# A two-layer transformer kernel on eight cores: opening reordered, last group's sums on VectorE, last expert by tiles

## Chip, cores and metric

The kernel runs on all 8 cores of one Trainium2 chip, as one launch. The metric is device time in microseconds, that of the slowest core. Each core has TensorE (PE, matrix products and transpositions through the identity), VectorE (DVE), ScalarE (ACT, activation functions), GpSimd (POOL) and SyncE (SP, which here issues every DMA). The engines run their own instruction queues in order and wait for one another through semaphores.

## The reference, cut to what matters

Input is `x` (2 x 1024 tokens, 128 wide). Two layers, each with an attention and a feed-forward part that read the same normalised input:

```
xn = layernorm(x)
x  = x + attn0(xn) + ffn0(xn)
xn = layernorm(x)
x  = x + attn1(xn) + ffn1(xn)
```

- `attn0` normalises `xn` again (`n1`), forms q, k (unit length, rotary), gates them with cumulative sums over time, softmax attention with one head, then an MLP.
- `ffn0` is a gated network: `silu(xn W1) * (xn W2)`, two Gelu layers of 512, and a projection. `W1` and `W2` are the gate weights.
- `attn1` is a depthwise convolution over tokens, then attention with 16 heads of 8.
- `ffn1` is attention with 16 heads of 8, a layernorm, a router that takes 2 of 8 experts for each token, all 8 experts computed and weighted by the gates, and a last layernorm:

```
for e in range(8): acc += gate[:, e] * (gelu(out1 @ We1[e] + be1[e]) @ We2[e] + be2[e])
return layernorm(out1 + acc)        # scaled by ln2_g, shifted by ln2_b
```

## The kernel before

Four cores share one batch entry of 1024 tokens. Each of them computes layer 0 whole (keys and values need all tokens), and of layer 1 the keys of all and the queries, experts and output of its own 256 tokens, two tiles of 128. All arithmetic is float32, but for the score products of layer 1, whose float32 operands are taken apart into bfloat16 parts. A float32 product of TensorE shows as two instructions.

**Opening.** SP's queue issues, in this order: both halves of `x`, the constants, `cols` (per-partition columns such as biases and scales), `wfz` (the gate weights, 512 KB), `w0`, `rot`, the two larger parts of `wf`, the rows, `w1`. VectorE normalises `x` in two blocks of 512 tokens (`stats`, a root on ScalarE, `first_norm`), then takes statistics of both blocks of `xn`, and normalises each again into `n1` (L399 to L403). TensorE, after warming products on zeros, transposes block 0 of `xn`, runs five more warming products and the units of `FIRST` (L79: gate units 0 and 1 of block 0, each a product with `W1` and one with `W2`), and only then transposes block 1 (L860 to L867). After that it transposes both blocks of `n1` and goes through `EARLY`: gate units 2 and 3, `qk`, `vw`, the gates, `v`, and so on. ScalarE copies each transposed block of `xn` out of PSUM and takes the root of a block of `n1` behind each copy (L1267 to L1270), then does the Silu of the gate units (L1272).

GpSimd waits for both blocks of `n1` (L1482), then makes bfloat16 constants, four picked identities and two memsets (`kslot`, `qslot`), and only behind these takes `nrm` and `rn` (L1504, L1505), the inverse lengths of q and k, from ScalarE's sums of squares (L1284). With `rn` ScalarE scales q and k, goes on to the gate exponentials, and VectorE to the scans; the first scores of TensorE wait for their result.

The units' PSUM banks are handed out in turn over banks 2 to 7 by `unit_banks` (L91): each gate unit takes two, so unit 3 takes the two of unit 0 and waits for VectorE's product of it.

**Last attention group.** Layer 1 goes through 8 groups of heads in 8 steps each; `sums` accumulates a group's output in bank 7 and ScalarE's `keep(g)` copies it to `o_st`. For the last group this copy stands behind the four Gelus of expert 0 (L1470). TensorE does both halves of `up(1)`, `down(0)`, then `gather(1)`, which needs all copies of the layer's groups, then `up(2)`, `down(1)` and so on (L1199 to L1209). `down(e)` puts both tiles of expert e into one PSUM bank and announces them together.

**End.** VectorE adds expert after expert to `acc` (L748). After the last it takes statistics of both tiles, GpSimd forms the inverse root (`inverse_root`, L1497 and L1498, an addition and a power), VectorE subtracts and scales (L754), multiplies by `ln2_g` (L755), adds to `x1_own`, which holds the rest of the result (L756), and SP stores both tiles with one DMA of 128 KB.

Of the kernel before, what the change touches and what calls it, by code (L numbers as in the profile page):

```python
# [74 lines left out]
def parts(kind, n, first=0, end=FC):  # L75
    return [(kind, n, k) for k in range(first, end)]


FIRST = parts("z", 0, 0, 2)  # L79
EARLY = (parts("z", 0, 2, 4) + [("qk", 0, 0), ("vw", 0, 0)] + [(kind, n, 0) for n in range(2) for kind in ("gate", "clock", "p")]  # L80
# [77 lines left out]
NDMA = dict(x0=1, x1=1, cst=1, rot=1, cols=1, rows=len(ROWS), w0=1, wfz=1, wfh1=1, wfh2=1, w1=1, sel_k=1, sel_q=1, we1=2, we2=2,  # L158
# [32 lines left out]
def build(nc, t, out):  # L191
    ctx = ExitStack()
    with ctx:
        def sb(name, shape, dt=F32):
            return ctx.enter_context(nc.sbuf_tensor(name, shape, dt))
# [4 lines left out]
        def flat(a):  # L200
# [49 lines left out]
        eps0 = sb("eps0", [P, 1])[:, :]  # L250

# [60 lines left out]
            "bias_psum acc_ready up_ready up_done down_ready down_kept f_var f_rs ao_ready out_ready").split()}  # L312
# [6 lines left out]
        def tiled(a):  # L319
            return a.rearrange("p (j d) -> p j d", d=D)  # L320
# [44 lines left out]
        def _(dve):  # L365
# [372 lines left out]
            for e in range(EXP):  # L738
                if e == 1:
                    heads_out(1)  # L740
                if e == 3:
                    dve.wait_ge(S["ao_ready"], 1)
                    dve.wait_ge(S["x1_own_ready"], 1)
                    link(v.tensor_tensor(x1_own, x1_own, ps[:, 6, 0:OWN], ALU.add))
                    link(v.tensor_tensor(tiled(x1_own), tiled(x1_own), rep("l2b", OT), ALU.add))
                dve.wait_ge(S["down_ready"], e + 1)
                for j in range(OT):
                    ins = v.scalar_tensor_tensor(out=acc_of(j), in0=ps[:, 4 + e % 2, tile(j)],  # L748
                                                 scalar=gates[:, j, e:e + 1], in1=acc_of(j), op0=ALU.mult, op1=ALU.add)
# [10 lines left out]
        def _(pe):  # L760
# [29 lines left out]
            def unit(kind, n, k=0):  # L790
# [37 lines left out]
                elif kind == "z":  # L828
                    pe.wait_ge(landed["wfz"], 16)
# [30 lines left out]
            for s in range(2):  # L860
                pe.wait_ge(S["xn_ready"], s + 1)
                turn(s, lambda j: xn_tok[:, tile(s * BT + j)]).then_inc(S["xn_t_psum"], 1)
                if s == 0:
                    for _ in range(WARM_LATER):
                        mm(ps[:, 7, :], zeros[:, 0:P], zeros, start=True, stop=True)
                    for u in FIRST:
                        unit(*u)  # L867
# [320 lines left out]
            def down(e):  # L1188
                pe.wait_ge(S["up_done"], FC * (e + 1))
                if e >= 2:  # L1190
                    pe.wait_ge(S["down_kept"], e - 1)
                for j in range(OT):
                    for fc in range(FC):
                        at = (e * FC + fc) * D
                        ins = mm(ps[:, 4 + e % 2, tile(j)], qk[:, e % 2, fc * OWN + j * P:fc * OWN + (j + 1) * P],  # L1195
                                 we2[:, at:at + D], start=fc == 0, stop=fc == FC - 1)
                ins.then_inc(S["down_ready"], 1)

            for half in range(2):  # L1199
                up(1, half)  # L1200
# [12 lines left out]
        def _(act):  # L1213
# [53 lines left out]
            for s in range(2):  # L1267
# [195 lines left out]
            for e in range(EXP):  # L1463
# [6 lines left out]
                if e == 0:  # L1470
                    keep(ALL_G - 1)
# [3 lines left out]
        def _(pool):  # L1475
# [5 lines left out]
            g.memset(half[:, :], -0.5).then_inc(S["consts"], 1)  # L1481
            pool.wait_ge(S["n1_ready"], 2)  # L1482
# [74 lines left out]
            inverse_root(0, "f_var", 1, EPS1, "f_rs", OT)  # L1557
# [3 lines left out]
        def _(sp):  # L1561
# [8 lines left out]
            load("cols", cols[:, :], t["cols"])  # L1570
# [3 lines left out]
            load_ffn("wfz", 0, WF["h1"])  # L1574
# [49 lines left out]
            for g in range(ALL_G):  # L1624
# [16 lines left out]
                elif g == 3:  # L1641
                    load_conv(2)
                    load_conv(3)
            sp.wait_ge(S["out_ready"], 1)
            sp.dma_start(out.rearrange("(n p) d -> p n d", p=P), x1_own.rearrange("p (n d) -> p n d", d=D)
                         ).then_inc(stored, 16)
            sp.wait_ge(stored, 16)
# [78 lines left out]
```

## Time and profile before

| what | value |
|---|---|
| runs | 326.8, 327.76, 327.79 us; median 327.76 |
| profiled execution | 327.01 us |
| its spans, cores 0 to 7 | 324.0, 324.2, 323.4, 322.5, 324.1, 325.2, 324.5, 322.6 us |
| mean granted TensorE clock of the cores | 0.990 to 0.997 |
| busy, slowest core (5) | TensorE 291.3 us (90%), weight loads 163.6 (50%), VectorE 194.1 (60%), ScalarE 199.9 (61%), GpSimd 45.3 (14%) |
| chain that ended last | TensorE 57%, VectorE 18%, ScalarE 14%, GpSimd 3%, DMA 2% |

The page is that of core 5. Its chain of waits is followed back from the last instruction to whatever released each step, so an engine's share there is the time in which the end waited for it; its busy time is not. The time of a run is 1.8 us more than the span of its slowest core, which runs from the first to the last instruction.

### The profile page before, as it was taken

How to read it: one execution, taken by the hardware profiler on the slowest of the kernel's cores; microseconds unless marked ns; L12 is line 12 of the kernel's file. 1: busy time of each engine (PE TensorE's matmuls, PEld its weight loads, DVE VectorE, ACT ScalarE, POOL GpSimd, SP SyncE). 2: the span in 40 equal slices, each digit the busy share in tenths (PEclk: the TensorE clock that was granted, in tenths of full speed). 3: DMA queues.
4: the chain of work that ended last, by engine and by line, in shares of the span. 5: the costliest groups of instructions: out<-in, count | busy, mean ns of one | idle time of the engine just before them, and what ended most of it. 6: DMA issues, size and time to landing. Idle time of an engine off the chain costs nothing.

```text
span 325.2 us, 4781 instructions; the slowest of 8 cores (322.5 to 325.2 us)
## 1 busy us (share of the span) xinstructions
PE 291.3 (90%) x1768; PEld 163.6 (50%) x1768; DVE 194.1 (60%) x355; ACT 199.9 (61%) x370; POOL 45.3 (14%) x84
## 2 busy tenths in 40 slices
PE   7689978978899999898978899999999999989991
PEld 2355443535445554785642445543434444448991
DVE  4659695896905401264358686688888994504214
ACT  2278995694336457216671865667778799984440
POOL 0083011000003204034020620001101102000001
PEclk9999999999999999999997999999999999999998
DMA  6987011000000200008000063000100000000000
GB/s 145 330 231 127 3 27 70 0 0 2 0 0 8 91 0 0 3 5 256 0 0 0 3 188 105 13 13 8 15 11 2 2 1 3 0 2 1 2 0 16
DMA packets 10951, 13.67 MB, mean 42 GB/s; under 512 B 5160, under 2 KB 7728, under 8 KB 10544
## 3 DMA queue, kind: packets, MB, share of 16 engines
q1 hardware_dynamic: 10928, 13.37, 15.5%
q8 instruction: 14, 0.23, 0.3%
q14 instruction: 9, 0.07, 0.1%
HBM read 12.86 MB, written 0.46 MB: 41 GB/s over the span
## 4 chain that ended last, share of the span: by engine, by line
PE 57%; DVE 18%; ACT 14%; issue 3%; POOL 3%; DMA 2%; SPq 1%; POOLq 0%; ACTq 0%; DVEq 0%
PE ps L779 9%; PE ps L1039 7%; PE ps L1061 6%; PE ps L1075 6%; ACT qk L1433 5%; PE ps L1195 4%; DVE neg_m L626 4%; PE ps L1144 4%; PE ps L786 3%; DMA wf<-in_wf 2%; PE ps L849 2%; PE ps L916 2%; PE ps L887 2%; DVE big L508 2%; DVE big L495 2%
## 5 line engine op out<-in xcount | busy, mean ns | idle before, releaser
L626 DVE TENSOR_REDUCE neg_m<-ps 128x1 f32<-128x1024 f32 x64 | 75.9, 1221 | 17.6 <-PE ps L1039 17.4
L1433 ACT ACTIVATE qk<-ps 128x512 f32<-128x512 f32 (+1 forms) x128 | 73.1, 600 | 17.5 <-PE ps L1061 17.0
L779 PE MATMUL ps<-we,wf 128*128 128x512 f32 x128 | 57.7, 596 | 2.1 <-ACT we L1244 2.1
L779 PEld LDWEIGHTS ps<-we,wf 128*128 128x128 f32 x128 | 23.3, 190 | 28.0 <-issue 27.1
L1061 PE MATMUL ps<-qslot,kslot 128*128 128x256 bf16 x128 | 24.4, 275 | 0.9 <-issue 0.9
L1061 PE MATMUL ps<-qk,kslot 128*128 128x256 bf16 x128 | 23.0, 275 | 0.4
L1039 PE MATMUL ps<-kslot,qslot 128*128 128x512 bf16 x64 | 19.7, 400 | 3.0 <-DVE neg_m L626 1.6
L1468 ACT ACTIVATE qk<-ps,cols 128x256 f32<-128x256 f32 x32 | 13.0, 477 | 12.4 <-PE ps L1144 12.4
L1075 PE MATMUL ps<-qk,wf 128*32 128x256 f32 x256 | 20.5, 391 | 0.0
L1061 PEld LDWEIGHTS ps<-qslot,kslot 128*128 128x128 bf16 x128 | 10.2, 97 | 20.2 <-ACT qk L1433 8.4
L1039 PE MATMUL ps<-kslot,qk 128*128 128x512 bf16 x64 | 19.1, 380 | 1.2 <-DVE neg_m L626 1.1
L748 DVE SCALAR_TENSOR_TENSOR stage<-ps,gates,stage 128x128 f32<-128x128 f32 x16 | 4.9, 346 | 24.2 <-PE ps L1195 24.2
L772 PE MATMUL ps<-big,wf 128*128 128x512 f32 x32 | 15.0, 602 | 3.2 <-DMA wf<-in_wf 1.6
L1497 POOL TENSOR_SCALAR sd<-mv 128x4 f32<-128x4 f32 (+1 forms) x5 | 1.9, 371 | 115.2 <-DVE mv L374 115.1
L1377 ACT ACTIVATE kslot<-ps,cst 128x512 bf16<-128x512 f32 x16 | 10.7, 685 | 9.8 <-PE ps L962 9.7
L538 DVE TENSOR_REDUCE nm<-ps 128x1 f32<-128x128 f32 (+7 forms) x8 | 6.1, 758 | 17.2 <-PE ps L889 17.2
L1144 PE MATMUL ps<-stage_t,we 128*128 128x256 f32 x64 | 16.2, 389 | 0.0
L1195 PE MATMUL ps<-we,qk 128*128 128x128 f32 x128 | 15.5, 276 | 0.7 <-ACT qk L1468 0.7
L1195 PEld LDWEIGHTS ps<-we,qk 128*128 128x128 f32 x128 | 15.2, 192 | 1.3 <-ACT qk L1468 1.1
L1061 PEld LDWEIGHTS ps<-qk,kslot 128*128 128x128 bf16 x128 | 9.7, 98 | 10.6 <-ACT qk L1433 5.1
L1336 ACT ACTIVATE qk<-ps,nm 128x128 f32<-128x128 f32 (+7 forms) x8 | 5.9, 741 | 13.3 <-DVE nm L538 13.3
L962 PE MATMUL ps<-big,we 128*128 128x512 bf16 x48 | 13.0, 396 | 1.0 <-ACT qslot L1383 0.6
(235 smaller groups left out, 478.6 us busy)
## 6 DMA issues: line engine op xcount, KB each, us to landing
we<-in_L_ffn_We SPq DMA_DIRECT2D x2, 1024.0 KB, 7.7
wf<-in_wf SPq DMA_DIRECT2D x1, 1280.0 KB, 18.3
rot<-in_rot SPq DMA_DIRECT2D x1, 1024.0 KB, 12.6
wf<-in_wf SPq DMA_DIRECT2D x1, 1024.0 KB, 14.8
w<-in_w SPq DMA_DIRECT2D x1, 960.0 KB, 9.9
we<-in_sel_k SPq DMA_DIRECT2D x1, 768.0 KB, 4.5
we<-in_sel_q SPq DMA_DIRECT2D x1, 768.0 KB, 4.6
w<-in_w SPq DMA_DIRECT2D x1, 580.0 KB, 19.9
```

Of the source, the lines that this page charges most:

```text
L626: v.tensor_reduce(neg_m[:, g % 2, at:at + 1], pair, AX.X, ALU.max, negate=True).then_inc(S["ring_free"], 1)
L772: ins = mm(ps[:, b, :], wf[:, WF[w] + fc * P:WF[w] + (fc + 1) * P], xn_t[:, blk(n)], start=True, stop=True)
L779: ins = mm(ps[:, bank, :], wf[:, at:at + P], src[:, blk(fc)], start=fc == 0, stop=fc == FC - 1)
L962: ins = mm(ps[:, bank, :], sel_k[:, at:at + P], k_parts[:, part, blk(s)], start=part == 0, stop=part == PARTS - 1)
L1039: ins = mm(ps[:, bank + f, :], qslot[a][:, own_slot(h), tile(qt)], kslot[a][:, h // 2, blk(f)], start=True, stop=True)
L1061: ins = mm(ps[:, score_bank(n), pair * OWN:(pair + 1) * OWN], kslot[a][:, h // 2, tile(s)], qslot[a][:, own_slot(h), :], start=True, stop= ...
L1075: ins = mm(ps[VW * i:VW * (i + 1), 7, 0:OWN], va[a][:, s, GH * (g % GROUPS) + i, :], probs_of(a, step, (i % 2) * 2 * OWN + (i // 2) * OWN, ...
L1144: ins = mm(ps[:, 2 * (e % 2) + half, m * OWN:(m + 1) * OWN], we1[:, at:at + P], o1_t, start=True, stop=True)
L1195: ins = mm(ps[:, 4 + e % 2, tile(j)], qk[:, e % 2, fc * OWN + j * P:fc * OWN + (j + 1) * P], we2[:, at:at + D], start=fc == 0, stop=fc == ...
L1377: ins = fn(kslot[0][:, u, blk(s)], ps[:, slot_bank(i), :], ACT.Identity, bias=cst[:, CST["ones"]:CST["ones"] + 1])
L1433: fn(probs_of(a, step, par * 2 * OWN, 2 * OWN), ps[:, score_bank(n), :], ACT.Exp, scale=HEAD_SCALE[a]).then_inc(S["probs_done"], 1)
L1468: fn(qk[:, e % 2, fc * OWN:(fc + 1) * OWN], ps[:, 2 * (e % 2) + fc // 2, (fc % 2) * OWN:(fc % 2 + 1) * OWN], ACT.Gelu, bias=col("be1", e * ...
```

## The change

- *Opening, loads.* The gate weights are loaded in two DMAs: `wfz_a` holds the columns of units 0 and 1 in `W1` and `W2`, `wfz_b` those of units 2 and 3 (rows of 1 KB, two for each partition). `wfz_a` goes ahead of `cols`, `wfz_b` behind it.
- *Opening, TensorE.* Gate unit 0, the transposition of block 1 of `xn`, gate units 1 and 2, then the transpositions of `n1`. Gate unit 2 moves from `EARLY` to `FIRST`.
- *Opening, ScalarE.* The copy of block 0, both roots of `n1`, a dummy Silu (which loads the table), the copy of block 1, the Silu of units 0 and 1.
- *Last group.* VectorE copies the last group's sums, when its ring work is done; TensorE gathers between the two halves of `up(1)`.
- *End.* `down(7)` puts tile 1 into bank 7 and announces each tile. VectorE takes each tile through sum, statistics and subtract-and-multiply by `ln2_g`; ScalarE takes the root (with a table load behind its last Gelu), VectorE the reciprocal, scales and adds, and SP stores each tile with its own DMA. GpSimd has no part in it.

```diff
-FIRST = parts("z", 0, 0, 2)
-EARLY = (parts("z", 0, 2, 4) + [("qk", 0, 0), ...
+FIRST = parts("z", 0, 0, 3)
+EARLY = (parts("z", 0, 3, 4) + [("qk", 0, 0), ...
...
-            for e in range(EXP):
+            dve.wait_ge(S["av_steps"], KT * ALL_G)
+            v.tensor_copy(o_st[:, (ALL_G - 1) % GROUPS, :], ps[:, 7, 0:OWN]).then_inc(S["o_kept"], 1)
+            for e in range(EXP - 1):
...
-            stats(0, acc_of, "f_var", OT)
-            dve.wait_ge(S["f_rs"], 1)
-            link(scaled(0, acc_of, acc_of, OT))
-            link(v.tensor_tensor(tiled(acc), tiled(acc), rep("l2g", OT), ALU.mult))
-            v.tensor_tensor(x1_own, x1_own, acc, ALU.add).then_inc(S["out_ready"], 1)
+            e = EXP - 1
+            l2g = rows[:, ROWS.index("l2g"), :]
+            for j in range(OT):
+                dve.wait_ge(S["down_ready"], e + 1 + j)
+                link(v.scalar_tensor_tensor(out=acc_of(j), in0=ps[:, (5, 7)[j], tile(j)], scalar=gates[:, j, e:e + 1],
+                                            in1=acc_of(j), op0=ALU.mult, op1=ALU.add))
+                link(v.bn_stats(st[:, 0, j, :], acc_of(j)))
+                v.bn_aggr(mv[:, 0, j, :], st[:, 0, j, :]).then_inc(S["f_var"], 1)
+                dve.wait_ge(S["f_var"], j + 1)
+                link(v.scalar_tensor_tensor(out=acc_of(j), in0=acc_of(j), scalar=mv[:, 0, j, 0:1], in1=l2g,
+                                            op0=ALU.subtract, op1=ALU.mult))
+            for j in range(OT):
+                own = x1_own[:, tile(j)]
+                dve.wait_ge(S["f_sd"], j + 1)
+                link(v.reciprocal(rs[:, 0, j:j + 1], sd[:, 0, j:j + 1]))
+                v.scalar_tensor_tensor(out=own, in0=acc_of(j), scalar=rs[:, 0, j:j + 1], in1=own,
+                                       op0=ALU.mult, op1=ALU.add).then_inc(S["out_ready"], 1)
...
-                    pe.wait_ge(landed["wfz"], 16)
+                    pe.wait_ge(landed["wfz_a"], 16)
+                    if k >= FC // 2:
+                        pe.wait_ge(landed["wfz_b"], 16)
...
+            turn_xn(0)
+            for _ in range(WARM_LATER):
+                mm(ps[:, 7, :], zeros[:, 0:P], zeros, start=True, stop=True)
+            unit(*FIRST[0])
+            turn_xn(1)
+            for u in FIRST[1:]:
+                unit(*u)
...
+                        bank = 7 if e == EXP - 1 and j == OT - 1 else 4 + e % 2
...
+                    if e == EXP - 1 or j == OT - 1:
+                        ins.then_inc(S["down_ready"], 1)
+
+            up(1, 0)
+            gather(1)
+            up(1, 1)
             for e in range(EXP):
-                if e == 1:
-                    gather(1)
...
+            xn_turned(0)
+            for s in range(2):
                 root(s, 2 + s + 1)
+            fn(warm, eps0, ACT.Silu)
+            xn_turned(1)
             act.wait_ge(landed["cols"], 16)
-            units(FIRST)
+            units(FIRST[:2])
...
-                if e == 0:
-                    keep(ALL_G - 1)
+            fn(warm, eps1, ACT.Sqrt)
+            for j in range(OT):
+                act.wait_ge(S["f_var"], j + 1)
+                fn(sd[:, 0, j:j + 1], mv[:, 0, j, 1:2], ACT.Sqrt, bias=eps1).then_inc(S["f_sd"], 1)
...
+            g.memset(eps1, EPS1)
...
-            inverse_root(0, "f_var", 1, EPS1, "f_rs", OT)
...
-            load_ffn("wfz", 0, WF["h1"])
+            load_gates("wfz_a", 0, HID // 2)
+            load("cols", cols[:, :], t["cols"])
+            load_gates("wfz_b", HID // 2, HID)
...
+            for j in range(OT):
+                sp.wait_ge(S["out_ready"], j + 1)
+                sp.dma_start(out[tile(j), :], x1_own[:, tile(j)]).then_inc(stored, 16)
+            sp.wait_ge(stored, 16 * OT)
```

## Rows read from the trace of the kernel before

**Rows 1.** The chain of waits, opening, core 5: start us, us, what.

```profile
2.79 8.01 DMA wf<-in_wf
...
10.84 3.70 PE ps L772 x8
...
16.05 1.13 DVE stage L379 x4
...
25.48 0.26 POOL nrm L1504
```

**Rows 2.** Instructions in time, core 5: start, us, engine, line, operation, out<-in, count.

```profile
11.49 0.30 ACT L1219 ACTIVATE sd<-mv,eps 128x4 f32<-128x4 f32 x1 [2.10 <-DVE mv L374]
...
12.24 0.38 DVE L374 BATCH_NORM_AGGREGATE mv<-st 128x2 f32<-128x6 f32 x4
...
12.72 1.12 DVE L379 TENSOR_SCALAR stage<-big,mv,rs 128x128 f32<-128x128 f32 x4
...
15.02 0.60 ACT L1269 ACTIVATE big<-ps 128x512 f32<-128x512 f32 x1 [3.23 <-PE ps L765]
...
15.82 1.28 ACT L1239 ACT_TABLE_LOAD   x1
15.83 0.18 DVE L388 RECIPROCAL rs<-sd 128x4 f32<-128x4 f32 x1 [1.99 <-ACT sd L1219]
...
19.63 0.69 ACT L1239 ACTIVATE stage<-ps,cols 128x512 f32<-128x512 f32 x1
...
20.35 0.75 DVE L444 SCALAR_TENSOR_TENSOR we<-ps,cols,stage 128x512 f32<-128x512 f32 x1 [1.03 <-ACT stage L1239]
...
21.14 1.89 PE L804 MATMUL ps<-w,stage_t 128*128 128x256 f32 x8
```

**Rows 3.** The same of VectorE on core 3, opening.

```profile
12.20 1.11 DVE L379 TENSOR_SCALAR stage<-big,mv,rs 128x128 f32<-128x128 f32 x4
...
14.31 1.12 DVE L379 TENSOR_SCALAR stage<-big,mv,rs 128x128 f32<-128x128 f32 x4
```

**Rows 4.** The same of VectorE and GpSimd, core 5, around 47 us.

```profile
47.10 0.69 DVE L503 TENSOR_TENSOR big<-big 128x512 f32<-128x512 f32 x1
47.12 1.05 POOL L1504 TENSOR_SCALAR nrm<-ss 128x8 f32<-128x8 f32 x1 [19.64 <-ACT stage L1284]
```

**Rows 5.** The same, core 5, hand-over from the last attention steps to the experts.

```profile
283.84 0.41 DVE L707 COPY g_t<-ps 8x256 f32<-8x256 f32 x1 [0.68 <-PE ps L1109]
...
289.48 1.99 PE L1144 MATMUL ps<-stage_t,we 128*128 128x256 f32 x8
...
292.14 2.05 PE L1195 MATMUL ps<-we,qk 128*128 128x128 f32 x16 [0.67 <-ACT qk L1468]
...
294.12 1.07 PE L1085 MATMUL ps<-stage,cst 128*32 128x256 f32 x16
```

**Rows 6.** The chain of waits, end of core 5: start us, us, what.

```profile
315.13 3.58 PE ps L1195 x32
...
318.81 0.62 DVE stage L748 x2
...
319.45 0.50 DVE st L371 x2
```

**Rows 7.** Instructions in time, SyncE's queue at the end, core 5.

```profile
322.93 0.41 SPq L1645 DMA_DIRECT2D out<-big  x1
```

**Rows 8.** DMA issues, core 5: out<-in, queue, count, KB each, us from issue to landing.

```profile
out<-big SPq DMA_DIRECT2D x1, 128.0 KB, 1.9
...
qb_dram<-big SPq DMA_DIRECT2D x1, 64.0 KB, 1.6
...
cols<-in_cols SPq DMA_DIRECT2D x1, 31.0 KB, 5.3
```

**Rows 9.** Stretches of core 5: busy us (count) by engine; clock, DMA share, GB/s.

```profile
168.00:172.00 4.00, 1.84 (x10) 0.81 (x10) 2.20 (x4) 2.29 (x4) 1.40 (x1) 1.00 0.00 0
172.00:174.00 2.00, 1.90 (x5) 0.72 (x6) 2.00 (x3) 0.00 (x0) 0.00 (x0) 0.54 0.00 0
```

More of the change, by code:

```diff
@@ L76, in parts @@
     return [(kind, n, k) for k in range(first, end)]
-FIRST = parts("z", 0, 0, 2)
-EARLY = (parts("z", 0, 2, 4) + [("qk", 0, 0), ("vw", 0, 0)] + [(kind, n, 0) for n in range(2) for kind in ("gate", "clock", "p")]
+FIRST = parts("z", 0, 0, 3)
+EARLY = (parts("z", 0, 3, 4) + [("qk", 0, 0), ("vw", 0, 0)] + [(kind, n, 0) for n in range(2) for kind in ("gate", "clock", "p")]
          + [("v", 0, 0), ("v", 1, 0)] + parts("h1", 0, 0, 2) + [("turn", 0, 0)] + parts("h1", 0, 2, 3) + [("qk", 1, 0)]
@@ L157 @@
 ROT, ROTN = offsets((("cos", KT * D), ("sin", KT * D)))
-NDMA = dict(x0=1, x1=1, cst=1, rot=1, cols=1, rows=len(ROWS), w0=1, wfz=1, wfh1=1, wfh2=1, w1=1, sel_k=1, sel_q=1, we1=2, we2=2,
+NDMA = dict(x0=1, x1=1, cst=1, rot=1, cols=1, rows=len(ROWS), w0=1, wfz_a=1, wfz_b=1, wfh1=1, wfh2=1, w1=1, sel_k=1, sel_q=1, we1=2, we2=2,
             be2=1)
@@ L250, in build @@
         eps0 = sb("eps0", [P, 1])[:, :]
+        eps1 = sb("eps1", [P, 1])[:, :]
         kslot = [sb(f"kslot{a}", [P, PAIRS, SEQ], BF16) for a in range(2)]
@@ L311, in build @@
             "wo_ready o_var o_rs o_n o_t_psum o_t_kept route_ready route_sum route_exp gates_ready gt_psum gt_kept "
-            "bias_psum acc_ready up_ready up_done down_ready down_kept f_var f_rs ao_ready out_ready").split()}
+            "bias_psum acc_ready up_ready up_done down_ready down_kept f_var f_sd ao_ready out_ready").split()}
         b_stored, stored = sem("b_stored"), sem("stored")
@@ L859, in _, with turn_xn @@
             pe.wait_ge(landed["cst"], 16)
-            for s in range(2):
+            def turn_xn(s):
                 pe.wait_ge(S["xn_ready"], s + 1)
                 turn(s, lambda j: xn_tok[:, tile(s * BT + j)]).then_inc(S["xn_t_psum"], 1)
[L863 to L867, printed above, removed]
+            turn_xn(0)
[5 more added lines that the diff above has]
+                unit(*u)
             for s in range(2):
@@ L1194, in down @@
                         at = (e * FC + fc) * D
-                        ins = mm(ps[:, 4 + e % 2, tile(j)], qk[:, e % 2, fc * OWN + j * P:fc * OWN + (j + 1) * P],
+                        bank = 7 if e == EXP - 1 and j == OT - 1 else 4 + e % 2
+                        ins = mm(ps[:, bank, tile(j)], qk[:, e % 2, fc * OWN + j * P:fc * OWN + (j + 1) * P],
                                  we2[:, at:at + D], start=fc == 0, stop=fc == FC - 1)
-                ins.then_inc(S["down_ready"], 1)
-            for half in range(2):
-                up(1, half)
+                    if e == EXP - 1 or j == OT - 1:
[3 more added lines that the diff above has]
+            up(1, 1)
             for e in range(EXP):
-                if e == 1:
-                    gather(1)
                 if 0 < e < EXP - 1:
@@ L1266, in _, with xn_turned @@
                 root(s, s + 1)
-            for s in range(2):
+            def xn_turned(s):
                 act.wait_ge(S["xn_t_psum"], s + 1)
                 fn(xn_t[:, blk(s)], ps[:, s, :], ACT.Copy).then_inc(S["xn_t_kept"], 1)
+            xn_turned(0)
+            for s in range(2):
                 root(s, 2 + s + 1)
+            fn(warm, eps0, ACT.Silu)
+            xn_turned(1)
             act.wait_ge(landed["cols"], 16)
-            units(FIRST)
+            units(FIRST[:2])
             for s in range(2):
@@ L1569, in _, with load_gates @@
             load("cst", cst[:, :], t["consts"])
-            load("cols", cols[:, :], t["cols"])
+            def load_gates(name, first, end):
+                gates_of = lambda w: w[:, 0:WF["h1"]].rearrange("p (m f) -> p m f", m=2)[:, :, first:end]
+                load(name, gates_of(wf), gates_of(t["wf"]))
             def load_ffn(name, first, end):
                 load(name, wf[:, first:end], t["wf"][:, first:end])
-            load_ffn("wfz", 0, WF["h1"])
+            load_gates("wfz_a", 0, HID // 2)
+            load("cols", cols[:, :], t["cols"])
+            load_gates("wfz_b", HID // 2, HID)
             load("w0", w0[:, :], t["w0"])
@@ L1643, in _ @@
                     load_conv(3)
[L1644 to L1647, printed above, removed]
+            for j in range(OT):
+                sp.wait_ge(S["out_ready"], j + 1)
+                sp.dma_start(out[tile(j), :], x1_own[:, tile(j)]).then_inc(stored, 16)
+            sp.wait_ge(stored, 16 * OT)
 def laid_out(x):
```

## The prediction

> **What bounds the kernel now.** I read the time of each core first: 322.5 to 325.2 us, the profiled core the slowest. Next the page, where TensorE is busy for 90% of the span and the chain of waits gives it 57%: most of the span is a line of work through TensorE that the change leaves as it is. The change touches three places, and there I followed the chain of waits and then the instructions in order of time.
>
> In the opening the chain does not run through TensorE for long [rows 1]. It goes through the load of the gate weights (until 10.80 us), the first two gate units (3.70), the transposition of the second half of xn, ScalarE's copy of it, a root, VectorE's second normalisation (16.05 + 1.13 = 17.18), and then through GpSimd's casts, picked identities and two memsets, until `nrm` starts at 25.48. GpSimd's queue is 25.48 - 17.18 = 8.30 us long from that normalisation to `nrm`, so what starts the queue is what the opening costs. The reader should see that the first normalised block was done at 12.72 + 1.12 = 13.84 [rows 2], and that VectorE then stood still until 15.83 for a root that was queued on ScalarE behind a transposition, behind two gate units, behind a load.
>
> At the hand-over to the experts [rows 5] TensorE waits 0.67 us for the Gelus of expert 0, and does the gather only after `down(0)`; from there to the end of the last `down` it has no gap worth naming. After that comes a chain of single small operations from 318.81 to 322.93, and the store [rows 6, 7].
>
> **Opening: roots ahead of the second copy.** ScalarE now does root 4 before it waits for the second transposition. VectorE's last aggregates of block 1 end at 12.24 + 0.38 = 12.62; a root takes 0.30 [rows 2], so 12.95 with a hand-over. VectorE is in the first normalisation until 13.84, then a reciprocal (0.18, 0.2 with its hand-overs) and four subtractions (1.12): 15.20. That is 17.18 - 15.20 = **1.98 us** earlier, and GpSimd's unchanged 8.30 us puts `nrm` at 23.50 instead of 25.48. The added memset of `eps1` stands in GpSimd's queue far ahead of its wait, beside the loads: nothing.
>
> What is late next? `nrm` also needs the sums of squares on ScalarE. On TensorE the first gate unit needs the first half of the gate weights. Its load takes the place of `cols` in SP's queue, issued at about 2.3. It lands no earlier than `cols` did from there, 2.3 + 5.3 = 7.6 [rows 8], and, if halving it were worth nothing, at the old 10.8. I take the middle, 9.2, because half of the bytes are in front. The copied first half of xn and the five warming matmuls are there by 9.4, an estimate from the wait that the load still ended at 10.8; so 9.4 counts. Two units took 3.70 [rows 1], one 1.8: unit 0 to 11.2, the transposition of block 1 (0.45) to 11.7, units 1 and 2 to 15.3, the two transpositions of the second normalisation to 16.2. ScalarE: root until 12.95, Silu's table now loaded ahead (1.28) and the dummy until 14.45, the second copy (0.60) 15.05, the first Silu (0.69) 15.75; VectorE's product (0.75) 16.5, which frees the banks of unit 3 [rows 2]. Unit 3 ends at 18.3, `qk` (1.89) at 20.2. The squares end at most 25.48 - 21.14 - 1.89 = 2.45 after `qk` does, so at 22.65. That is 0.85 before GpSimd is free: GpSimd remains the last, and 1.98 stands. Everything after `nrm` hangs on it (unit rows, gate exponentials, VectorE's scans, the first scores) and on no load: SP issues each later load some 0.5 later for the one more ahead of it, and `cols` lands perhaps 1.5 later, about 9, where ScalarE first wants it at 15.
>
> Core 3, whose gate weights landed early, ended this normalisation at 14.31 + 1.12 = 15.43; by the same sum it would be 12.20 + 1.11 + 0.25 + 1.12 = 14.68 [rows 3]: 0.75 earlier. That is the low end of this term. The high end is 2.5, for an execution whose gate weights land half a microsecond later than in the profiled one.
>
> **GpSimd against VectorE.** `nrm` takes 0.26 at 25.48, but the same shape took 1.05 for the second block, beginning at 47.12 beside VectorE's product of two tensors [rows 1, 4]. Starting 2 us earlier can put it beside such an operation: up to 0.8 lost. The Trainium skill, "SBUF — State Buffer", section "SBUF: two separate sides", says that the two engines share a pair of ports as a lock, so that GpSimd's read waits for a whole VectorE operation with two SBUF inputs. By that rule `nrm` would wait if VectorE's second `sizes` operation, by my sum due at 23.5, has just begun, and the opening would gain 1.2; by the row of 0.26 it gains 1.98.
>
> **Last group's sums on VectorE.** TensorE's `up(1)`, 8 instructions in 1.99 from 289.48, and the gather, 1.07, now stand before `down(0)` [rows 5]: 289.48 + 1.99 + 1.07 = 292.54, against the wait until 292.14 now. After `down(0)` (294.12 - 292.14 = 1.98) the next `up` starts at 294.55 instead of 294.12 + 1.07 = 295.19: **0.6 us**. The gather needs VectorE's copy: the last sums stand ahead of `up` and end by 289.6, a copy of 256 columns takes 0.41 (the kept gates [rows 5]), so 290.05, before the first half of `up` ends at 290.5. If the copy were over 0.45 later, the gather would stall by the difference, so I keep 0.2 as the low end and the whole gap of 0.67 as the high one. VectorE has nothing queued behind this copy but expert 0's sum, due at 294.6; the copy that ScalarE loses lay beside TensorE's work.
>
> **Last expert tile by tile.** In the profiled time the last `down` ends at 315.13 + 3.58 = 318.71; the last tile's 8 of 32 instructions are 0.9 of it, so tile 0 is there at 317.82 and VectorE starts at 317.92. From the pairs in [rows 6] I estimate 0.35 for one product and 0.29 for one statistics, from four aggregates in 0.38 [rows 2] 0.17 for one, and 0.02 between. Tile 0: 318.27, 318.58, 318.77, and subtract-multiply 319.14. Tile 1, in VectorE's queue behind it: 319.51, 319.82, 320.01, 320.38. ScalarE's roots (0.30) end at 319.1 and 320.35, beside that; its table for Sqrt is loaded after the last Gelus, well before. Then a reciprocal (0.18) and a product for each tile: 320.93 and 321.45. SP issues the first store at 320.95, the second at 321.5, against 322.93 now [rows 7]: 1.43. A store of 128 KB lands 1.9 after its issue, one of 64 KB elsewhere 1.6 [rows 8]: another 0.3. Sum **1.7 us**; bounds 0.9 (ten steps 0.05 longer each, nothing from the smaller store) to 2.0. What goes is GpSimd's `add` and `pow` with two hand-overs; what is last is VectorE's own queue. On the store the Trainium skill speaks against halving: "DMA: Bandwidth & Descriptors", section "Rules for kernel authors", wants many small transfers put into one, since under 64 KB one pays mostly overhead. By that page's fixed 2 us per DMA the smaller store would save 0.15 and not 0.3, and the term would be 1.55, an estimate.
>
> **Sum.** 1.98 + 0.6 + 1.7 = 4.3 us. The profiled execution took 327.01 (span 325.2, and 1.8 around it): 322.7. The median of the runs is 327.76, 0.75 above it, and would give 323.5; an execution with later gate weights loses more to the old opening, so I take a value between: **323.2 us**, which stands for 327.5 before.
>
> **Rivals.**
> 1. *The port wait:* `nrm` takes 1.05 instead of 0.26. For it: [rows 4] and my sum, which puts both operations at 23.5. Against: for the first block it ran free, with VectorE busy beside it. 3.5 us gained: 324.0. Chance 0.18.
> 2. *TensorE's queue is last in the opening:* rows of 1 KB instead of 4 KB make the two loads slow, and unit 0 stands before the transposition of block 1 in TensorE's queue. It decides when the first half lands after 10.9 (9.4, 0.6 of slack at unit 3, 0.85 at `nrm`); if the opening then gains nothing, 2.3 remain: 325.2. Against: the whole load was there at 10.8. Chance 0.12.
> 3. *Slower, by TensorE's clock:* after 168 to 172 us, where TensorE worked for 1.84 of 4 us, its granted clock was 0.54 in the next 2 us [rows 9], mostly the lower level, 1.2 GHz. Should the new order bring such a fall into the experts, where matmuls follow without a gap, each microsecond of them costs one more. It decides at 4.3 us of work at the lower level; 6 us would give 323.2 + 6 = 329.2. Against: after the change TensorE waits less in the opening and at the experts, not more. Chance 0.03.
> 4. *The change does not do what it says* at the end, because tile 1 queues behind tile 0 on VectorE: that is in the low end of 0.9.
>
> **Numbers.** The forecast has 0.64, rivals 1 to 3 0.18, 0.12 and 0.03, no change 0.03. Low ends 0.75 + 0.2 + 0.9 from 327.76 give 325.9, high ends 2.5 + 0.67 + 2.0 from 327.01 give 321.8; the ends hardly all meet, and runs differ by 1 us, so 8 in 10 lies in 321.6 to 325.2, which takes in the first two rivals. 0.3% is 0.98 us, about what can be told from no change here: faster 0.94, within 0.03, slower 0.03.
>
> **What would show it.** Right: VectorE's second normalisation of the opening ends near 15.2 with no wait for ScalarE; GpSimd's memsets run straight into `nrm` at 23.5; the first scores come 2 us earlier; the gather lies before `down(0)` and TensorE does not wait there; no GpSimd after the last expert, and the first store about 0.5 before the second. Wrong: `nrm` waits for ScalarE's squares (rival 2) or is long (rival 1); a granted clock under 1 in the experts (rival 3); first scores that come when they did.

## The result, and the profile after

The changed kernel took 322.79 us in the median of four executions (322.35 to 323.39), the kernel before 327.28 in the four beside it (325.96 to 327.79). The ratio is 0.988, with a 95% interval of 0.9854 to 0.9906: 3.9 us less by the ratio, 4.5 between the two medians. The forecast was 323.2. The profiled execution took 323.39, its slowest core 321.6.

In some of the executions below, groups of cores ran most of the span at a granted clock of 0.81, whatever the kernel; such cores are left out of every comparison (n says how many cores of a profiled execution are left), so that no whole execution of roots_only or end_only can be compared.

One view carries most of what follows. On every core of a profiled execution I read the time of six events in order of time: the end of the opening's second normalisation (n1, read as the start of GpSimd's first cast behind it), the start of `nrm`, the first scores, the first item of the ring, ScalarE's table load ahead of the experts' Gelus, and the start of TensorE's last row of `down` (32 instructions: those of the last two experts, which follow on each other without a pause). The table has the means over the n cores, in us; the last two columns are the stretch from the last `down` to the end of the span, and the span.

| kernel | n | n1 | n1 to nrm | nrm to scores | scores to ring | ring to Gelus | Gelus to last down | to the end | span |
|---|---|---|---|---|---|---|---|---|---|
| before | 8 | 16.41 | 8.25 | 27.54 | 117.17 | 118.46 | 25.74 | 10.24 | 323.81 |
| changed | 8 | 14.95 | 8.25 | 28.08 | 117.12 | 118.10 | 24.81 | 8.62 | 319.93 |
| open_only | 8 | 14.90 | 8.25 | 28.15 | 117.10 | 118.36 | 25.74 | 10.24 | 322.75 |
| roots_only | 6 | 14.77 | 8.84 | 27.57 | 117.17 | 118.49 | 25.74 | 10.23 | 322.82 |
| group_only | 4 | 16.47 | 8.26 | 27.54 | 117.17 | 117.96 | 24.81 | 10.24 | 322.45 |
| end_only | 6 | 16.53 | 8.24 | 27.55 | 117.17 | 118.31 | 25.74 | 8.62 | 322.15 |
| two_first | 6 | 14.70 | 8.24 | 27.76 | 117.15 | 118.34 | 24.81 | 8.64 | 319.63 |
| fill | 4 | 14.87 | 8.24 | 27.92 | 117.03 | 117.98 | 24.82 | 8.61 | 319.48 |
| memsets_later | 6 | 14.88 | 7.42 | 27.81 | 117.15 | 118.15 | 24.81 | 8.62 | 318.83 |
| one_store | 6 | 14.77 | 8.24 | 28.03 | 117.13 | 117.97 | 24.81 | 8.90 | 319.85 |
| both | 8 | 14.87 | 7.47 | 27.62 | 117.08 | 117.98 | 24.81 | 8.64 | 318.46 |
| after_again | 4 | 14.77 | 8.24 | 28.09 | 117.12 | 117.96 | 24.82 | 8.62 | 319.62 |
| before_ring_fill | 8 | 16.76 | 8.26 | 27.54 | 117.08 | 117.97 | 25.74 | 10.26 | 323.60 |
| before_memsets_later | 8 | 16.60 | 8.18 | 27.61 | 117.17 | 118.21 | 25.75 | 10.23 | 323.75 |

Between the two slowest cores (core 5 before, core 7 after) the span fell by 3.6: 1.1 is there when the ring starts (170.19 to 169.07) and the Gelus come (289.22 to 288.12), 0.93 in the experts, 1.61 from the start of the last `down` row on (10.25 to 8.64). So the opening's edit won 1.84 at n1, and kept little more than half of it.

**The opening.** GpSimd's queue on the slowest core of the changed kernel (instructions in time: start, us, engine, line, operation, out<-in, count; in brackets idle time and what ended it):

```profile
15.39 0.29 POOL L1516 CAST ident_b<-cst 128x128 bf16<-128x128 f32 x1 [14.22 <-DVE stage L380]
...
18.29 3.51 POOL L1523 MEMSET kslot<- 128x4096 f32 x1
21.74 1.81 POOL L1524 MEMSET qslot<- 128x2048 f32 x1
23.64 0.24 POOL L1536 TENSOR_SCALAR nrm<-ss 128x8 f32<-128x8 f32 x1
23.96 1.98 POOL L1537 TENSOR_TENSOR rn<-nrm,half 128x8 f32<-128x8 f32 x1
```

What the other engines did there, same core and view:

```profile
9.77 1.96 PE L788 MATMUL ps<-big,wf 128*128 128x512 f32 x4 [0.30 <-ACT big L1293]
...
12.00 3.60 PE L788 MATMUL ps<-big,wf 128*128 128x512 f32 x8
...
12.91 0.30 ACT L1242 ACTIVATE sd<-mv,eps 128x4 f32<-128x4 f32 x1 [0.88 <-DVE mv L375]
...
14.21 1.12 DVE L380 TENSOR_SCALAR stage<-big,mv,rs 128x128 f32<-128x128 f32 x4
...
23.72 0.69 DVE L441 SCALAR_TENSOR_TENSOR big<-big 128x512 f32<-128x512 f32 x1
...
25.11 0.69 DVE L441 SCALAR_TENSOR_TENSOR big<-big 128x512 f32<-128x512 f32 x1
```

The reader should see the normalisation end at 14.21 + 1.12 = 15.33 with no wait for ScalarE (17.18 in [rows 1]), the memsets run straight into `nrm`, and `rn` take 1.98 (1.96 to 1.98 over the cores) with two of VectorE's operations on two SBUF inputs beside it. In the kernel before it took 1.66 or 1.67 on every core, with one such operation beside it; core 5:

```profile
25.82 1.67 POOL L1505 TENSOR_TENSOR rn<-nrm,half 128x8 f32<-128x8 f32 x1
...
26.33 0.69 DVE L440 SCALAR_TENSOR_TENSOR big<-big 128x512 f32<-128x512 f32 x1
```

**Ahead of the first scores.** TensorE, instructions in time, core 5 of the kernel before:

```profile
48.33 3.67 PE L779 MATMUL ps<-we,wf 128*128 128x512 f32 x8 [1.80 <-ACT we L1244]
53.02 0.49 PE L887 MATMUL ps<-big 128*128 128x128 f32 x2 [1.02 <-DVE big L511]
```

Core 0 of the changed kernel, whose clock stayed at 1.00:

```profile
46.39 3.67 PE L795 MATMUL ps<-we,wf 128*128 128x512 f32 x8 [2.39 <-ACT we L1267]
51.08 0.49 PE L909 MATMUL ps<-big 128*128 128x128 f32 x2 [1.02 <-DVE big L512]
```

and core 7, the slowest:

```profile
46.80 5.37 PE L795 MATMUL ps<-we,wf 128*128 128x512 f32 x8 [2.40 <-ACT we L1267]
52.00 0.38 PE L909 MATMUL ps<-big 128*128 128x128 f32 x2
```

The same eight matmuls of the first h2 unit stand behind the same wait for ScalarE's Gelus; on core 7 they are 1.70 slower, the 1.02 of slack ahead of the first scores is gone, and the scores (L909) wait for TensorE and no longer for VectorE: they come 28.36 behind `nrm` instead of 27.83, 0.53 later. (By the rows 1.70 - 1.02 would be 0.68, but the modelled end of the unit runs 0.17 into the scores.) Stretches of core 7 (busy us and count of PE, PEld, DVE, ACT, POOL; then granted clock, DMA share, GB/s), here and at the ring's start, where [rows 9] answers:

```profile
46.00:48.00 2.00, 1.20 (x3) 0.68 (x4) 1.97 (x3) 0.65 (x2) 1.92 (x2) 1.00 0.83 307
48.00:50.00 2.00, 2.00 (x3) 0.68 (x2) 1.97 (x1) 1.59 (x7) 0.38 (x1) 0.50 0.18 74
50.00:52.00 2.00, 2.00 (x4) 0.87 (x3) 1.38 (x2) 0.59 (x3) 0.00 (x0) 0.65 0.00 0
...
168.00:170.00 2.00, 0.93 (x4) 0.32 (x4) 0.30 (x1) 1.51 (x3) 0.28 (x1) 1.00 0.00 0
170.00:172.00 2.00, 1.11 (x4) 0.43 (x4) 2.00 (x2) 0.00 (x0) 0.00 (x0) 0.72 0.00 0
172.00:174.00 2.00, 2.00 (x7) 0.66 (x5) 1.28 (x2) 0.67 (x1) 0.00 (x0) 0.50 0.00 0
```

A clock of 0.50 is the lower of the two levels, 1.2 GHz. The fall at 48 was on no core before and on cores 3, 4, 6 and 7 after; the one at the ring's start on cores 1, 4, 5 and 6 before and on core 7 alone after.

**The experts and the end**, core 7, instructions in time (answering [rows 5 to 7]):

```profile
288.38 1.13 PE L1166 MATMUL ps<-stage_t,we 128*128 128x256 f32 x4
289.44 1.07 PE L1107 MATMUL ps<-stage,cst 128*32 128x256 f32 x16
290.44 1.13 PE L1166 MATMUL ps<-stage_t,we 128*128 128x256 f32 x4
291.41 1.95 PE L1218 MATMUL ps<-we,qk 128*128 128x128 f32 x16
293.19 1.89 PE L1166 MATMUL ps<-stage_t,we 128*128 128x256 f32 x8
...
288.57 0.42 DVE L740 COPY stage<-ps 128x256 f32<-128x256 f32 x1 [3.02 <-PE ps L1097]
...
312.94 3.73 PE L1218 MATMUL ps<-we,qk 128*128 128x128 f32 x32
...
315.88 0.35 DVE L760 SCALAR_TENSOR_TENSOR stage<-ps,gates,stage 128x128 f32<-128x128 f32 x1 [0.28 <-PE ps L1218]
...
317.20 0.35 DVE L760 SCALAR_TENSOR_TENSOR stage<-ps,gates,stage 128x128 f32<-128x128 f32 x1
...
318.72 0.35 DVE L771 SCALAR_TENSOR_TENSOR big<-stage,rs,big 128x128 f32<-128x128 f32 x1
...
319.10 0.84 SPq L1684 DMA_DIRECT2D out<-big  x2
319.18 0.35 DVE L771 SCALAR_TENSOR_TENSOR big<-stage,rs,big 128x128 f32<-128x128 f32 x1
```

The gather lies between the halves of `up`, `down(0)` starts without a wait, GpSimd is gone from the end, and behind the last `down` VectorE is the chain.

### The profile page after: what moved, and what is told of

Read it like the earlier page. It is cut to its first block, busy times and chain, and to the rows that moved or that the text cites. A ratio compares the mean times of both kernels' runs of the same rounds, so it can differ in the third digit from the quotient of the medians.

```text
span 321.6 us, 4791 instructions; the slowest of 8 cores (319.1 to 321.6 us)
## 1 busy us (share of the span) xinstructions
PE 293.7 (91%) x1768; PEld 164.4 (51%) x1768; DVE 195.0 (61%) x358; ACT 201.9 (63%) x374; POOL 44.7 (14%) x83
## 4 chain that ended last, share of the span: by engine, by line
PE 58%; ACT 17%; DVE 17%; issue 3%; POOL 3%; DMA 1%; ACTq 0%; DVEq 0%; POOLq 0%
PE ps L795 10%; PE ps L1061 8%; PE ps L1083 6%; PE ps L1097 6%; ACT qk L1462 5%; PE ps L1166 5%; PE ps L1218 4%; DVE neg_m L627 4%; PE ps L802 3%; PE ps L867 2%; PE ps L938 2%; PE ps L909 2%; PE ps L984 2%; DVE st L372 1%; DMA big<-in_L_attn_x 1%
## 5 line engine op out<-in xcount | busy, mean ns | idle before, releaser
L795 PE MATMUL ps<-we,wf 128*128 128x512 f32 x128 | 59.4, 610 | 2.7 <-ACT we L1267 2.7
L1576 POOL CAST m_split<-neg_m 128x8 bf16<-128x8 f32 x8 | 1.5, 190 | 83.5 <-DVE neg_m L627 83.5
```

Source lines behind the costliest of these rows:

```text
L795: ins = mm(ps[:, bank, :], wf[:, at:at + P], src[:, blk(fc)], start=fc == 0, stop=fc == FC - 1)
```

## The experiments

**The parts alone.** Four kernels made from the one before.

open_only: the two gate loads, TensorE's and ScalarE's order as in the change; sums and end as before.

> The kernel before with the reordered opening alone. Theory (the opening's loss is spent before the first scores): the second normalisation ends at 15.0 to 15.5 us on every core, nrm runs at 23.3 to 23.7 without an idle gap of GpSimd ahead of it, rn takes about 2.0 instead of 1.67, TensorE waits about 2.4 us for ScalarE ahead of the first h2 unit, and the first scores of the slowest core start at 52.0 instead of 53.0. Hand-over to the experts and end as before. Time 326.3 (1.0 less). Rival one (all of the 1.98 reaches the first scores, and what the changed kernel lacks is lost elsewhere): 51.0 and 325.3. Rival two (a fall of TensorE's clock at the start of the ring gives the rest back): first scores 1.0 earlier, but 327.3.

Measured: n1 ended at 14.45 to 15.63, `rn` took 1.95 to 1.98, and the mean first scores came 0.9 earlier (51.30 against 52.20). TensorE's clock fell ahead of the first scores on 5 of 8 cores and at the ring's start on 3. The one execution that can be compared took 325.67, beside 326.55 and 327.58, which lies between the theory's time and rival one's and does not decide; over all executions the mean span was 322.65 (24 cores) against 323.84 (42). The stretches speak for the theory: 1.5 are won at n1, 0.6 given back before the first scores. The slowest core started its first scores at 51.77, 1.25 ahead of before.

roots_only:

```diff
-            for s in range(2):
+
+            def xn_turned(s):
                 act.wait_ge(S["xn_t_psum"], s + 1)
                 fn(xn_t[:, blk(s)], ps[:, s, :], ACT.Copy).then_inc(S["xn_t_kept"], 1)
+
+            xn_turned(0)
+            for s in range(2):
                 root(s, 2 + s + 1)
+            fn(warm, eps0, ACT.Silu)
+            xn_turned(1)
```

> The kernel before, with one edit: ScalarE takes its two later square roots ahead of the copy of the second block; the loads and TensorE's order stay. Theory (the roots' place alone frees the second normalisation): it ends at 15.0 to 15.5 us, nrm at 23.3 to 23.7, and the time is that of the reordered opening within 0.3: about 326.3. Rival (the two loads and the third z unit ahead are needed too, since the squares would otherwise end behind GpSimd's queue): nrm starts behind an idle gap at 24.5 or later, and the time falls by less than 0.5: 326.8 to 327.3.

Measured: n1 ends at 14.57 to 15.01 on all eight cores (the clock stood at 1.00 on all of them in the opening), so the order of the roots alone frees it. On three cores `nrm` still ran where theory put it, 8.25 behind n1, and there the first scores came 27.53 or 27.54 later, with no fall of the clock. On the others the rival was right too; core 1, where the undivided gate weights landed at 11.34, GpSimd and TensorE in time:

```profile
24.46 0.32 POOL L1510 TENSOR_SCALAR nrm<-ss 128x8 f32<-128x8 f32 x1 [1.69 <-ACT qk L1290]
...
11.38 3.70 PE L772 MATMUL ps<-big,wf 128*128 128x512 f32 x8 [2.16 <-DMA wf<-in_wf]
```

`nrm` waits 1.69 for the squares, as the second rival of the forecast had it, and on cores 2 and 6 it waited 0.85 and 1.27. On these three cores the gate weights landed 8.0 to 8.5 us after their issue, on the three without a wait 6.3 to 6.9. In the changed opening, with the memsets ahead of it, `nrm` waits on no core, and the third gate unit ahead is not needed for that, as two_first below shows; the two loads and the place of the transposition were not separated. Mean first scores: 51.19, no later than with the whole opening (51.30). The mean span over all executions is 322.49 (28 cores) against open_only's 322.65 (24): no gain of the opening's other edits shows.

group_only: VectorE's copy ahead of the experts, ScalarE's copy gone, the gather between `up(1, 0)` and `up(1, 1)`.

> The kernel before, with VectorE instead of ScalarE keeping the last group's sums and the gather between the halves of the second expert's first layer. Theory: from ScalarE's Gelu table load to the last down unit 24.8 instead of 25.75 us, no wait ahead of the first down unit; time 0.9 less, 326.4. Rival (what the recorded forecast had): 0.6 less, 326.7. Second rival (the hand-over was shorter in the changed kernel because of TensorE's clock, not of the order): 25.7 us and 327.3.

Measured: 24.81, no wait ahead of `down(0)`; 0.93, not the 0.6 of the forecast, on each core alike. The one execution that can be compared took 325.93, beside 326.55 and 327.58. The instructions in time (core 6, then core 5 of the kernel before) say why:

```profile
291.47 1.95 PE L1197 MATMUL ps<-we,qk 128*128 128x128 f32 x16
293.25 1.89 PE L1146 MATMUL ps<-stage_t,we 128*128 128x256 f32 x8
294.98 1.95 PE L1197 MATMUL ps<-we,qk 128*128 128x128 f32 x16
...
295.12 1.99 PE L1144 MATMUL ps<-stage_t,we 128*128 128x256 f32 x8
296.95 1.95 PE L1195 MATMUL ps<-we,qk 128*128 128x128 f32 x16
```

`down(0)` lasts 293.25 - 291.47 = 1.78 when it follows on other matmuls; behind its wait [rows 5] it was 1.98. And the next `up` lasts 1.73 until `down(1)` starts, against 296.95 - 295.12 = 1.83 behind the gather before.

end_only: last expert and normalisation tile by tile, two stores.

> The kernel before, with the last expert and the last normalisation tile by tile and two stores. Theory: from the start of the last down unit to the end of the span 1.6 us less than before on the slowest core (8.7 instead of 10.2 to 10.3); time 325.7. Rival (the step to GpSimd and back is all of the gain, and each of the two stores costs as much as the one): 0.9 less, 326.4.

Measured: 8.62 instead of 10.24 from the last `down` to the end, on all six cores within 0.06: 1.62 less, as expected. The sum of the three parts' spans over all comparable cores is (323.84 - 322.65) + (323.84 - 322.71) + (323.84 - 322.27) = 3.9 (42, 24, 22 and 28 cores); the whole change has 323.81 - 319.93 = 3.9.

**What the opening still gives away.** Four kernels made from the changed one. In their profiled executions TensorE's granted clock was 0.81 from 26 to 30 us on every core and on cores 4 to 7 until about 40, so that TensorE came later against ScalarE; one_store, with the opening of the change, is the measure beside the other three.

two_first: `FIRST` has two gate units, `EARLY` begins with the third.

> The changed kernel, with two gate units instead of three ahead of the turns of the second normalisation on TensorE. Theory (the third unit puts TensorE further ahead; it then waits 2.4 instead of 1.8 us for ScalarE ahead of the first h2 unit, its clock falls behind that wait on about half of the cores, and rn meets one more VectorE operation on two inputs in SBUF): nrm stays at n1's end plus 8.25, rn 1.67 instead of 1.98, the wait 1.8, the h2 unit 3.67 on every core, nrm to first scores 27.53 on every core instead of 27.83 to 28.36. Mean span of undisturbed cores 0.3 to 0.5 below the changed kernel's. Rival one (the squares come later by the unit's 1.7 us and nrm waits for them): nrm 0.5 or more later, spans 0.3 or more above. Rival two (the fall of the clock is chance, not the wait): rn 1.67, but h2 units of 5.2 to 5.4 on some cores still.

Measured: `nrm` at 8.24 behind n1, so the squares were not late, and `rn` 1.67 on all cores. On cores 0 to 3 the wait ahead of h2 was 0.89 to 0.96, against 1.97 to 2.02 in one_store; no h2 unit was slow there, while one_store had two of four at 5.37. `nrm` to first scores: 27.55 to 27.58, against 27.85 to 28.40. The wait was half of the 1.8 expected, because of the clock before it; waits of 1.78 to 1.81 with two units ahead are those of roots_only, and there too `rn` took 1.67 and no h2 unit was slow. On cores 4 to 7 two units ahead lost: `nrm` to first scores was 28.13 to 28.15, against 27.84 or 27.85 in one_store, since the scores waited for TensorE there (h2 began 32.88 behind n1 instead of 32.11 to 32.59). So the theory holds where TensorE is early; the ratio to the kernel before is 0.9849 (0.9802 to 0.9895), which does not tell it from the change.

fill:

```diff
                 elif kind == "h2":
+                    if n == k == 0:
+                        for _ in range(2):
+                            mm(ps[:, bank, :], w0[:, 0:P], xt, start=True, stop=True)
...
             pe.wait_ge(S["q_parts_kept"], 1)
+            def spin(times):
+                for _ in range(times):
+                    mm(ps[:, 6, :], ident_b[:, :], kslot[0][:, 0, 0:BLK], start=True, stop=True)
+            spin(5)
...
             for i, item in enumerate(RING_START):
+                if i == 2:
+                    spin(3)
                 ring_work(*item)
```

> The changed kernel, with matmuls whose results are overwritten put into TensorE's waits: two of 128x512 f32 ahead of the first h2 unit, five and three of 128x512 bf16 ahead of the ring's first and third item. Theory (the clock falls because TensorE stood still): no two-microsecond stretch between 44 and 54 or 168 and 178 us with a granted clock below 0.95 on an undisturbed core, h2 unit 3.67 everywhere, ring start to Gelu table load 117.97 everywhere instead of 119.05 on some; the slowest undisturbed core 1.0 to 1.5 us below the changed kernel's, mean 0.3 to 0.5 below. Rival (the falls come from the load after the wait, not from the wait): the same falls on as many cores, no gain, or 0.2 lost to the added matmuls.

Measured: no fall at 44 to 54 or 168 to 178 us on any core, ring to Gelus 117.96 to 118.01, ratio 0.9865 (0.9817 to 0.9914). The gain expected of the slowest core does not show: in two of four executions it was at 322.3, and in the profiled one of these cores 6 and 7 had a granted clock of 0.81 from 298 to 312 us, which this edit does not touch.

memsets_later: `g.memset(kslot[1])` and `g.memset(qslot[0])` stand behind the first `rn`.

> The changed kernel, with GpSimd's two memsets (3.5 and 1.8 us) moved from ahead of nrm to behind the first rn. Theory (nrm stands in GpSimd's queue behind them, the squares end 0.98 earlier): nrm at 22.7 instead of 23.64 where the second normalisation ends at 15.4, that is at its end plus 7.3 to 7.4, and first scores 0.9 earlier, unless the h2 wait grows. Rival one (the memsets now run beside VectorE's rotation and share its port): nrm as above, but nrm to first scores longer by 0.5 or more. Rival two (TensorE's wait ahead of h2 takes it): first scores earlier by less than 0.5, with clock falls on more cores.

Measured, core 0, GpSimd in time:

```profile
21.90 0.32 POOL L1534 TENSOR_SCALAR nrm<-ss 128x8 f32<-128x8 f32 x1 [4.46 <-ACT qk L1313]
22.30 1.67 POOL L1535 TENSOR_TENSOR rn<-nrm,half 128x8 f32<-128x8 f32 x1
23.92 3.51 POOL L1537 MEMSET kslot<- 128x4096 f32 x1
```

`nrm` now waits for the squares and comes 7.41 behind n1, 0.83 earlier; with `rn` at 1.67, n1 to first scores is 35.02 to 35.05 on cores 0 to 3, against 36.09 to 36.65 in one_store. `nrm` to first scores is 27.62, 0.08 more than the 27.54 of the kernel before, but not for the memsets: `nrm` itself takes 0.32 when it starts out of a wait, 0.24 behind the memsets, and on roots_only's cores 1, 2 and 6, where it waits with the memsets still ahead of it, the stretch is 27.61 or 27.62 too. Rival one is out. Rival two as well: the earlier `rn` also brings ScalarE's Gelus forward, and TensorE waits less (0.90 to 0.99 on cores 0 to 3, against 1.97 to 2.02). Ratio 0.9852 (0.9803 to 0.9901).

one_store: one store of 128 KB again, behind both tiles.

> The changed kernel, with one store of 128 KB behind both tiles instead of two of 64 KB. Forecast on record (the second, smaller store is 0.3 shorter): last issue to end of span longer by 0.3, spans 0.2 to 0.3 above the changed kernel's. Rival (the first store delays the second: both are issued within 0.45 us): same, or 0.1 to 0.2 below.

Measured: 8.90 from the last `down` to the end, against 8.62: 0.28 more, so the forecast's 0.3 for the smaller store stands. The DMA view has 1.8 us from issue to landing for the one of 128 KB, 1.6 for those of 64 KB.

**Together, and the ring.**

both: the edits of fill and of memsets_later in the changed kernel.

> The changed kernel, with the two memsets behind the first rn and with the overwritten matmuls in TensorE's waits ahead of h2 and at the ring's start. Theory (the two edits act on different places, 1.0 on the chain to nrm and 1.1 where a clock fall would come): nrm at n1's end plus 7.4, rn 1.67, no fall of the clock at 44 to 54 or 168 to 178 us on any core, first scores 1.0 earlier than in the changed kernel; time 1.2 to 2.0 below the changed kernel's run beside it. Rival (the earlier first scores meet the ring's start in another phase and the gain is the memsets' alone): 0.9 to 1.0 below.

Measured: `nrm` 7.40 or 7.41 behind n1 on seven cores (7.92 on core 4), `rn` 1.66 or 1.67, no fall of the clock in either stretch on any core; 320.79 and 321.21 in its two executions that can be compared, ratio 0.9817 (0.9761 to 0.9873), beside 323.34 for the changed kernel in one: 2.1 to 2.6 less, more than expected; the mean span, a better measure with so few, is 318.46 over all executions (44 cores) against 319.97 (48): 1.5 less, as expected. Stretches of its slowest core, 5:

```profile
46.00:48.00 2.00, 2.00 (x5) 0.82 (x5) 2.00 (x1) 0.57 (x3) 1.40 (x1) 1.00 0.89 319
48.00:50.00 2.00, 1.46 (x4) 0.38 (x2) 1.93 (x3) 2.00 (x8) 0.00 (x0) 1.00 0.16 65
...
170.00:172.00 2.00, 1.48 (x8) 0.38 (x7) 2.00 (x3) 0.69 (x1) 0.00 (x0) 1.00 0.00 0
172.00:174.00 2.00, 1.50 (x7) 0.40 (x5) 2.00 (x3) 0.69 (x1) 0.00 (x0) 1.00 0.00 0
```

The clock stays at 1.00, the cores' spans lie within 318.1 to 319.0 (319.1 to 321.6 for the changed kernel), and this version is faster than the kernel before by its interval, and than the changed kernel by the mean spans.

after_again: the changed kernel once more.

> The changed kernel itself, run beside the others: 4.0 to 4.9 below the kernel before, clock falls at 46 to 50 us on some cores and at 170 to 174 us on one or a few.

Measured: 323.34 in the one execution that can be compared (325.94 to 328.46 for the kernel before beside it, median 327.1): 3.8 less, a little under the expected range; falls at 46 to 50 us on 5 of 8 cores, none at the ring's start on the four cores left there.

before_ring_fill: the `spin` edits of fill at the ring's start, put into the kernel before.

> The kernel before, with overwritten matmuls in TensorE's two waits at the ring's start alone (five and three of 128x512 bf16). Theory (the waits of 1.38 and 0.89 us let the clock fall, and the fall costs 1.08 on the cores that it hits, which in the kernel before are the late ones): no core with a clock below 0.95 between 168 and 178 us, ring start to Gelu table load 117.97 on every core, time 0.7 to 1.1 less. Rival (falls are chance or come from elsewhere): some cores at 119.05 still, no difference.

Measured: no fall, 117.96 to 117.98 from ring to Gelus on all eight cores, as expected; but the ratio is 0.9986 (0.9957 to 1.0014), which tells it neither from no difference nor from the 0.7 to 1.1 expected, and the mean span 323.48 (88 cores) against 323.79 (156). The mechanism was right; the price on the time stays open. A fall costs 0.7 to 1.1 on a core that it hits, about one in four (below), which fits the 0.3 of the mean span; the time is that of the latest core, which in the profiled execution was late for another reason (n1 ended at 18.15 on it).

before_memsets_later: the edit of memsets_later in the kernel before.

> The kernel before, with GpSimd's two memsets moved behind the first rn. Theory (there the squares end 8.05 behind the second normalisation's end and nrm runs 8.25 behind it, so the memsets hide all but 0.2): first scores 0.1 to 0.3 earlier, time 0 to 0.3 less. Rival (GpSimd's queue alone sets nrm in the kernel before too): nrm at n1's end plus 7.4, 0.9 less.

Measured: `nrm` at 8.18 behind n1 instead of 8.25, ratio 0.9984 (0.9957 to 1.001): in the kernel before, the squares were almost as late as GpSimd's queue, as the theory had it. First scores came no earlier from n1 (35.79 in both), as `nrm`, starting out of a wait, took 0.32 here.

## Why the prediction was right, and where it was not

- *n1 and `nrm`.* Forecast 15.20 and 23.50, measured 15.33 and 23.64; the squares were forecast to be 0.85 ahead of GpSimd, and memsets_later shows 0.83. The first half of the gate weights was no limit: unit 0 started at 9.77 behind ScalarE's copy. What moved n1 and narrowed its spread (15.49 to 17.23 over the cores before, 14.39 to 15.43 after) is the order of the roots: roots_only alone has 14.57 to 15.01. The two loads go with an earlier start of TensorE's units, on which the squares hang: with them unit 0 started at 8.71 to 10.02 in all profiled executions, with the undivided load at 9.11 to 11.77, and in roots_only `nrm` waited on the cores where unit 0 started at 9.90 or later.
- *"Everything after `nrm` hangs on it", and the first scores 2 us earlier*: this is the step that failed. They came 1.02 earlier on the slowest core. The forecast put what lies between `nrm` and the scores at its old length. Of the 1.84, 0.3 went into `rn` and 0.53 into the h2 unit at the lower clock, since the gate unit drawn ahead of the turns put TensorE further ahead of ScalarE. The wait ahead of h2 grew from 1.80 to 2.40, and only the 1.02 of slack on VectorE's chain kept the loss at 0.53. That two units ahead bring neither loss is shown by roots_only, and by two_first on cores 0 to 3. That the clock's fall follows from the wait is shown for the ring by fill, both and before_ring_fill; ahead of h2 it rests on the counts below and on four cores of fill, as in both the moved memsets shorten the wait too.
- *The port wait (first rival).* A wait that fits it came, at another instruction and at a smaller price: `nrm` ran in 0.24, `rn` lost 0.31, where it met two operations on two SBUF inputs instead of one. On core 6 of one_store, with the same opening, it met one, and of a second only the first 0.04 us, and took 1.67. The rows agree in kind with the Trainium skill, "SBUF — State Buffer", section "SBUF: two separate sides": one instruction holds the pair of ports that both engines need, and the other waits for all of it. That the ports are what `rn` waited for is argued from the rows; no run shows it by itself.
- *The clock (third rival).* I argued against it that TensorE would wait less in the opening. It waited more, and the clock fell there, not in the experts; nothing like the 6 us that this rival needed.
- *The hand-over*: mechanism right, 0.6 forecast, 0.93 measured. By the rows `down(0)` starts 0.37 later behind the Gelus' table load (0.40 forecast) and the gather gives back 1.00 (1.07). The term took `down(0)`'s 1.98 behind a wait for its length without one (1.78), which is 0.20, and left out 0.10 at the next `up`: 1.00 - 0.37 + 0.20 + 0.10 = 0.93.
- *The end*: 1.7 forecast, 1.62 measured over the cores and 1.61 between the slowest. The 0.3 of the smaller store was 0.28. The estimate of 0.15 by the Trainium skill, "DMA: Bandwidth & Descriptors", section "Anatomy of one DMA — SWDGE (gpsimd) path", from a fixed 2.0 us and the bytes at 436 GB/s, was too small here: 128 KB landed 1.8 to 1.9 after their issue and 64 KB 1.6, both in less than 2.0.
- *The sum*: 4.3 forecast from 327.01, 3.6 measured between the profiled executions. The opening's shortfall of 0.9 was partly covered by the experts' 0.33. A fall at the ring's start (1.08) hit the slowest core in both, so that it cancelled. So it is partly luck that 322.79 lies within 0.4 of 323.2.

## What to carry to other kernels

Work drawn ahead on one engine helps nobody if that engine then waits for another: look at which wait grows, and whether TensorE's clock falls behind it. Where that engine is the late one, as on cores 4 to 7 of two_first, the same work ahead pays. Before an instruction is made earlier, see what else stands in the queue ahead of it that could stand behind; here two memsets were free before the change and cost 0.83 after it. Where the time is that of the latest of eight cores, compare each stretch on all of them, because a gain that falls on some cores only may not reach the time.

## What the hardware showed beyond that

- The first h2 unit came behind a wait of 1.78 to 1.84 us in the kernels without the early third gate unit, and TensorE's clock stayed at 1.00 there on all 48 core records. Behind waits of 1.97 to 2.40 it fell to about 0.5 on 16 of 28 (4 of 8 changed, 5 of 8 open_only, 5 of 8 after_again, 2 of 4 one_store); behind waits of 0.87 to 0.99 on none of 20 (8 two_first, 8 memsets_later, 4 one_store). Which of the 28 it hits stays open.
- At the ring's start, behind waits of 1.38 and 0.89 to 1.10, it fell on 19 of 76 core records whose clock stood at 1.00 before; with matmuls in those waits on none of 24 (fill, both, before_ring_fill). Which of the cores it hits without them stays open.
- GpSimd's `rn`, 128x8, took 1.67 beside one of VectorE's operations on two SBUF inputs and 1.98 beside two; no run shows it beside none.
